# Gathered rows of the second stage summed by plain fp32 products in place of split high and low parts

### Which function is being tuned?

```python
def _gin_conv(x, src, dst, mlp):
    agg = jax.ops.segment_sum(x[src], dst, num_segments=N_NODES)
    h = (1.0 + EPS) * x + agg
    return mlp(h)
mlp1 = lambda h: jax.nn.relu(h @ w1 + b1) @ w2 + b2
mlp2 = lambda h: jax.nn.relu(h @ w3 + b3) @ w4 + b4
h = jax.nn.relu(_gin_conv(x, src, dst, mlp1))        # stage 1, (100000, 256)
return _gin_conv(h, src, dst, mlp2)                  # stage 2, (100000, 128), float32
```

### Which lines change?

The second stage multiplies the gathered fp32 rows themselves, by a matrix in plain fp32, through the helper that the other stages use. The high and low parts, their buffers and their semaphores go; the matrix is written to `pick`, a buffer shared by the stages, instead of `ones_at`; TensorE waits for the gather itself.

```diff
-        def add_split_windows(win, ps, b, hi_q, lo_q, pick_q, col):
-            bank = ps[:, 512 * b:512 * (b + 1)].rearrange("p (j c) -> p j c", c=COLS)
-            for w in range(win.n):
-                for part in (hi_q, lo_q):
-                    done = nc.tensor.matmul(bank[:, :, win.step * w:win.step * w + win.span], part[P, w, col:col + 128],
-                                            window_of(win, pick_q, w).rearrange("p (j c) -> p j c", c=win.span),
-                                            start=False, stop=(w == win.n - 1 and part is lo_q), skip_group_check=True)
-            return done
...
-                rhi = [st(f"{tag}rhi{q}", [128, win.n, HID], F32R) for q in range(RING)]
-                rlo = [st(f"{tag}rlo{q}", [128, win.n, HID], F32R) for q in range(RING)]
-                ones_at = [st(f"{tag}ones_at{q}", [128, PICKW], F32R) for q in range(RING)]
...
-                            last = V.tensor_scalar(window_of(win, ones_at[r], j), iota_cols[P, 0:PLACES * win.span],
+                            last = V.tensor_scalar(window_of(win, pick[r], j), iota_cols[P, 0:PLACES * win.span],
...
-                    def low(k, r, windows):
-                        dve.wait_ge(s_rhi, k + 1)
-                        for j in windows:
-                            last = V.tensor_tensor(rlo[r][P, j, :], rows[r][P, j, :], rhi[r][P, j, :].bitcast(F32), ALU.subtract)
-                        if win.n - 1 in windows:
-                            last.then_inc(s_rlo, 1)
...
-                        if n + 1 < G:
-                            low(k + 1, (n + 1) % RING, range(0, 1))
...
-                    def high(k, r):
-                        act.wait_ge(r_in[r], used4(k, r, 16 * win.n))
-                        A(rhi[r][P], rows[r][P, 0:win.n, :], ACT.Copy).then_inc(s_rhi, 1)
...
-                        if n + 2 < G:
-                            high(k + 2, (n + 2) % RING)
...
                                 if b == 0:
-                                    pe.wait_ge(s_rlo, k + 1)
-                                done = add_split_windows(win, psT[q], b, rhi[r], rlo[r], ones_at[r], 128 * b)
+                                    pe.wait_ge(r_in[r], used4(k, r, 16 * win.n))
+                                done = add_windows(win, psT[q], b, rows[r], pick[r], 128 * b, False)
```

More of the change, by code:

```diff
@@ L712, in phase2 @@
                 copied = ss(f"{phase}idx_copied")
-                s_rhi, s_rlo = ss(f"{phase}rhi"), ss(f"{phase}rlo")
                 s_yt, s_X = ss(f"{phase}yt"), ss(f"{phase}X")
@@ L819, in step @@
                             V.tensor_scalar(xs[o][P, :, IN_F], msum[o][P], 0.5, None, ALU.mult).then_inc(s_dve, 1)
-                        if n + 1 < G:
-                            low(k + 1, (n + 1) % RING, range(1, 2))
                         if n >= 3:
@@ L825, in step @@
                                                    op0=ALU.mult, op1=ALU.add).then_inc(s_var, 1)
-                        if n + 1 < G:
-                            low(k + 1, (n + 1) % RING, range(2, win.n))
                         if n + 2 < G:
@@ L849, in _ @@
                         picks(q, q, q)
-                    low(0, 0, range(win.n))
                     steps(dve, step)
@@ L882, in step @@
                             A(dev[1 - q][P], var[1 - q][P], ACT.Sqrt, bias=eps_col[P, 0:1], scale=1.0 / IN_F).then_inc(s_dev, 1)
-                    for q in range(2):
-                        high(q, q)
                     steps(act, step)
```

### What does the profiler show before the change?

The page is one execution under the profiler, slowest core; times in us unless marked ns, Lnnn a source line. Parts: engine busy times, 40 slices in busy tenths (PEclk is TensorE's granted clock), DMA queues, the critical chain, the costliest instruction groups (busy, mean ns, idle before and its releaser), DMA issues. The chain is left out here.

```text
span 5120.3 us, 107301 instructions
## 1 busy us (share of the span) xinstructions
PE 4507.6 (88%) x28462; PEld 4157.8 (81%) x28462; DVE 4067.4 (79%) x13517; ACT 3040.8 (59%) x5214; POOL 3335.4 (65%) x3049
## 2 busy tenths in 40 slices
PE   0899999999899999999997999999999966666664
PEld 0899999999788888888887999999999955555553
DVE  5899999999699999999997888888888834444442
ACT  0899999999677777777774555555555521111111
POOL 3777777777566666666664666656656568888885
PEclk9999999999899999999999999999999965555555
DMA  0455555555577777777773444444444444544443
GB/s 21 132 149 153 150 151 151 150 153 149 141 191 193 193 192 192 192 193 192 192 192 101 133 131 134 132 131 134 133 131 134 127 113 136 136 136 136 136 136 102
DMA packets 533045, 751.48 MB, mean 147 GB/s; under 512 B 242893, under 2 KB 252361, under 8 KB 532962
## 3 DMA queue, kind: packets, MB, share of 16 engines
q1 hardware_dynamic: 309902, 617.74, 42.7%
q0 software_dynamic: 221952, 132.80, 12.3%
q10 hardware_dynamic: 1108, 0.01, 0.0%
HBM read 503.32 MB, written 308.00 MB: 158 GB/s over the span
## 5 line engine op out<-in xcount | busy, mean ns | idle before, releaser
L434 PE MATMUL bank<-pick,rows 125*128 125x168 f32 x3600 | 816.7, 375 | 386.8 <-DMA rows<-z_rows,p4e_indices 384.7
L463 POOL DMA_INDIRECT rows<-in_x_dram,idx_ring x600 | 825.7, 1376 | 324.1 <-POOL idx_ring L459 169.1
L434 PEld LDWEIGHTS bank<-pick,rows 125*128 125x128 f32 x3600 | 676.2, 237 | 440.8 <-issue 400.1
L463 POOL DMA_INDIRECT rows<-h_rows,idx_ring x600 | 801.1, 1335 | 324.5 <-POOL idx_ring L459 168.5
L463 POOL DMA_INDIRECT rows<-x_rows,idx_ring x600 | 792.3, 1320 | 324.9 <-POOL idx_ring L459 169.9
L463 POOL DMA_INDIRECT rows<-z_rows,p4e_indices x600 | 765.7, 1276 | 227.5 <-issue 182.6
L407 ACT ACTIVATE act_f<-bank,b_col 128x500 f32<-128x500 f32 x800 | 538.0, 673 | 292.2 <-PE bank L391 292.2
L1179 ACT ACTIVATE p4e_zt<-bank,c_col 128x500 f32<-128x500 f32 x200 | 136.4, 682 | 817.0 <-PE bank L434 817.0
L1163 DVE TENSOR_TENSOR p4e_o<-bank,p4e_p 125x512 f32<-125x512 f32 x200 | 138.4, 692 | 555.0 <-PE bank L1196 555.0
L407 ACT ACTIVATE ahi<-bank,b_col 128x500 fp32r<-128x500 f32 x800 | 540.7, 676 | 0.0
L389 PE MATMUL bank<-tlo,w_hi 128*128 128x500 f32 x1200 | 507.2, 423 | 1.2 <-ACT ahi L407 1.2
(11 more groups left out here) (199 smaller groups left out, 13871.7 us busy)
## 6 DMA issues: line engine op xcount, KB each, us to landing
h_rows<-p1e_h SPq DMA_DIRECT2D x200, 448.0 KB
p2e_h<-h_rows SPq DMA_DIRECT2D x200, 448.0 KB
x_rows<-p2e_x SPq DMA_DIRECT2D x200, 227.5 KB
p3e_x<-x_rows SPq DMA_DIRECT2D x200, 227.5 KB
p1e_x<-in_x_dram SPq DMA_DIRECT2D x200, 224.0 KB
p2e_x<-in_x_dram SPq DMA_DIRECT2D x200, 224.0 KB
part_rows<-p3e_o SPq DMA_DIRECT2D x200, 224.0 KB
z_rows<-p3e_z SPq DMA_DIRECT2D x200, 224.0 KB
```

Of the source, the lines that this page charges most:

```text
L434: done = nc.tensor.matmul(bank[:, :, win.step * w:win.step * w + win.span], rows_q[P, w, col:col + 128], window_of(win, pick_q, w).rearran ...
L463: nc.gpsimd.indirect_dma_start(out=rows[q][P, w, 0:width], out_offset=None, in_=table, in_offset=bass.IndirectOffsetOnAxis(ap=ring[q_idx][ ...
```

### How long did it take before?

| | |
|---|---|
| time, median of 3 runs | 5118.41 us (5116.46 to 5118.79) |
| the profiled execution | 5121.99 us, span 5120.3 us |
| busy share of the span | PE 88%, PEld 81%, DVE 79%, ACT 59%, POOL 65% |
| granted TensorE clock, mean | 0.898 |

### What was predicted before the run?

The prediction took TensorE to bound the second stage. A half group growing 0.10 us made 38 us over 200 groups; less 4 us at the start, 5118.4 + 34 = 5152 us, range 5126 to 5168 us.

### Faster or slower?

The edit cost 1.5% of the run time.

| | before | after |
|---|---|---|
| time, median | 5117.66 us (5116.46 to 5118.79) | 5194.62 us (5192.64 to 5195.34) |
| ratio | | 1.015, interval 1.0132 to 1.0167 |
| span of the profiled execution | 5120.3 us | 5193.6 us |
| records of TensorE matmuls | 28462 | 28462 |
| records of VectorE, of ScalarE | 13517, 5214 | 12917, 5014 |

The change costs 77.0 us, 1.5%. The forecast was 5152 us, 34 us more than before, with a range up to 5168 us: the direction was right, and the size was less than half of what came. The spans of the two profiled executions differ by 73.3 us only, because the one of before took 5121.99 us, 4 us above its median. One execution of one experiment ran in a slow state, 6047.23 us at a mean granted clock of 0.709 for the kernel that multiplies the high part twice, and it moves that kernel's median from 5119.41 to 5119.78 us.

What follows compares the result with a forecast made beforehand.

Steps and rivals of the forecast that it cites:

- TensorE bounds the second stage, and relief of the others gives nothing back: Second stage, steady part: TensorE busy 1334.63 of 1360 us; removing VectorE subtractions and ScalarE copy gives nothing back.
- At the start of the stage perhaps 4 us of the 8.0 us wait goes: Start of second stage: first products wait 8.0 us for the low parts; perhaps 4 us of that goes.
- Two records for each fp32 product: Stage three shows six records for three fp32 products, so the machine was said to make two passes of each.
- A half group grows by 0.10 us, a group by 0.19 us, 38 us in all: Second stage on TensorE: half group from 1.07 to 1.17 us, the latter read in stage three; 38 us over 200 groups.
- 0.43 us instead of 0.35 us lies ahead of the products: From transposes' start to products: 0.43 us in stage three with fp32, 0.35 us in stage two with fp32r.
- The strongest way to the other side: 0.08 us belongs to stage three's transposes; products add 8 us, shorter split chain returns 20 us: 5106 us; chance faster 0.06.
- the 0.74 us: Products' share of stage three's 1.17 us half group, taken as the price of three fp32 products; stage two's were 0.72 us.

### Why the prediction had the direction right and the size wrong

The main cause: in the second stage TensorE is busy all of the time, and an fp32 product of 168 columns takes it 2 x 143 = 286 ns, while the two fp32r products that it replaces take 2 x 111 = 222 ns. Half as many product instructions are thus more work: 6 products of a group at 64 ns more are 0.38 us. A step, which is TensorE's work for one group, has two half groups, one for each half of the 256 features: four transposes and then the products of three windows. From 1500 to 2500 us the mean step grew from 6.703 to 7.097 us, 0.394 us or 79 us in 200 steps; some 2 us come back at the start of the stage, and the time grew by 77.0 us. With the products changed alone and all of the split work kept, the kernel took 5196.70 us against 5118.83 us before; that shows that the products are the cause.

Point by point:

- "TensorE bounds the second stage, and relief of the others gives nothing back" held. In 600 us of the steady part TensorE is busy for 600.00 us both before and after. With VectorE's subtractions gone but the number of fp32r products kept, the kernel took 5119.78 us, no difference from 5118.83 us. With fp32 products in both, the step is 7.097 us with and without the work of ScalarE and VectorE on the parts.
- "At the start of the stage perhaps 4 us of the 8.0 us wait goes" was right in kind and too large: the waits of TensorE there shrank by 2 us, and the fourth step begins at 1385.96 us instead of 1388.32 us. In the time 1 to 2 us are seen, which is about the noise.
- "Two records for each fp32 product" held: three products, six records.
- "A half group grows by 0.10 us, a group by 0.19 us, 38 us in all" is the step that failed. (Twice 0.10 us is 0.20 us; nothing hangs on that.) The first half group grows by 0.22 us (1.07 to 1.29 us), the second by 0.21 us (1.08 to 1.29 us), and the step by 0.39 us. The term that was mis-sized is the price of the six fp32 records: the prediction took 0.74 us, they take 0.86 us.
- "0.43 us instead of 0.35 us lies ahead of the products" held as a reading, and it is most of the forecast's growth. But the transposes need not be dearer for it, as is told below.
- The strongest way to the other side, 5106 us, needed the 0.08 us ahead of the products to belong to stage three's transposes, and a chain over ScalarE and VectorE that holds TensorE. The second stage has the 0.43 us too, and no such chain showed.

Where the 0.74 us came from is the lesson. It was read in the third stage from the first fp32 record to the start of the work behind it, an fp32r product. The same stretch of the kernel before, with one line more:

```profile
3206.81 1.02 PE L434 MATMUL bank<-pick,rows 125*128 125x168 f32 x6
3207.55 0.51 PE L389 MATMUL bank<-tlo,ws_hi 128*128 128x500 f32 x1
3207.90 0.39 PE L390 MATMUL bank<-thi,ws_lo 128*128 128x500 f32 x1
3208.13 0.39 PE L391 MATMUL bank<-thi,ws_hi 128*128 128x500 f32 x1
```

The six fp32 records begin 143 ns apart, but the fp32r product behind them begins 28 ns after the last of them (both in the trace of before):

```profile
3207.53 0.31 PE L434 MATMUL bank<-pick,rows 125*128 125x168 f32 x1
3207.55 0.51 PE L389 MATMUL bank<-tlo,ws_hi 128*128 128x500 f32 x1
```

That fp32r record lasts 0.51 us instead of 0.39 us, and the next one comes 0.35 us later, where the ones behind it come after 0.23 us. Read so, 0.12 us of the fp32 products' time stood inside the record of the work behind them, and 0.74 + 0.12 = 0.86 us is what they cost. In the second stage transposes follow the products, the last fp32 record keeps its 143 ns, and the whole 0.86 us shows ahead of them. Measured to the second start behind the products, less one 0.23 us spacing, the third stage gives 3207.90 - 3206.38 - 0.23 = 1.29 us for transposes and products: just what the second stage took afterwards. That the time belongs to the fp32 products, and not to the change from fp32 to fp32r, rests on this agreement; no run tests it by itself.

The same happens behind transposes, in the second stage of the kernel before:

```profile
2006.70 0.27 PE L425 MATMUL bank<-ident,p2e_h 126*128 126x126 f32 x1
2006.73 0.33 PE L444 MATMUL bank<-p2e_ones_at,p2e_rhi 125*128 125x168 f32 x1
```

The last transpose begins 28 ns ahead of the first fp32r product, where transposes are otherwise 107 ns apart, and the product behind that one comes after 0.16 us instead of 0.11 us. So the 0.35 us reads short by 0.08 us. If the four transposes cost 0.43 us in both kernels, the products are 0.64 us of the old half group's 1.07 us and not 0.72 us, and all of the growth of 0.22 us is theirs. The forecast had put 0.08 us of this on the transposes and lost 0.12 us at the end of the block.

With 1.29 us the sum would have been 2 x 0.22 x 200 = 88 us. The 77.0 us lie below it: the second half group grew by 0.21 us, the output transposes behind it got 0.03 us shorter (2008.53 to 2008.92 before, 2006.93 to 2007.29 after), and the start gave 2 us.

The columns explain why the two kinds of product do not scale alike. With 128 columns instead of 168 the fp32 form fell from 5194.62 to 5122.65 us, while the fp32r form stayed (5119.57 us against 5118.83 us): at 168 columns the fp32 product pays for its columns, the fp32r product pays something that does not depend on them. What that is was not tried.

### What carries over to other kernels?

Replacing split fp32r products by half as many fp32 products saved instructions of VectorE and ScalarE here, not TensorE time. Price both by the spacing of their starts at the width in question; here fp32 lost at 168 columns, where its columns bind it, and was about even at 128. To price a block of one kind of matmul from a trace, do not stop at the first start of the next kind; go on until the spacing is regular again, and subtract the regular spacings. Do so at each border inside the block too, before a cost is given to one of its parts. And work taken from engines that wait for TensorE is worth nothing while TensorE has no idle time.

### What did the runs show of the hardware?

- At a granted clock of 2.4 GHz an fp32r product with 128 weight columns costs 111 ns with 168 and with 128 moving columns alike. An fp32 product is two records, of 143 ns each with 168 columns and about 112 ns each with 128, so that at 128 columns one fp32 product costs TensorE about as much as two fp32r products (the kernels took 5122.65 and 5119.57 us).
- The record of an fp32r product right behind an fp32 product or a transpose begins 28 ns after it, where those are otherwise 143 ns (168 columns) and 107 ns apart, and the record behind that fp32r product comes late (0.35 us instead of 0.23 us behind fp32 products; 0.16 us instead of 0.11 us behind transposes). Behind fp32 products the fp32r record lasts 0.51 us instead of 0.39 us. A transpose behind an fp32 product does not begin early.
- From the first of four transposes to the next kind of work the trace shows 0.35 us ahead of fp32r products and 0.43 us ahead of fp32 products. The early start accounts for the 0.08 us.
